# Turning the gathered rows on TensorE instead of by DMA in the expert stage of a mixture-of-experts kernel

## The chip, the cores and the metric

The kernel runs on one core of one Trainium2 chip. The metric is the device time of one execution in microseconds (us).

## The reference

A batch of 32 sequences of 128 tokens with 512 features goes through a cross-attention layer and then a mixture-of-experts layer, each behind a layer norm and with a residual sum. The change touches only the second:

```python
def _moe(x, router_w, w1, w2):              # H=512, I=352, E=8, K=2, T=4096 tokens
    logits = xf @ router_w.T
    topk_vals, topk_idx = jax.lax.top_k(logits, K)
    topk_w = jax.nn.softmax(topk_vals, axis=-1)
    ...
    x_sorted = xf[order // K]
    y1 = jax.lax.ragged_dot(x_sorted, jnp.swapaxes(w1, 1, 2), counts)
    gate, up = jnp.split(y1, 2, axis=-1)
    y_act = jax.nn.silu(gate) * up
    y2 = jax.lax.ragged_dot(y_act, jnp.swapaxes(w2, 1, 2), counts)
    y_pairs = y2[inv] * exp_w[:, None]
    y = y_pairs.reshape(T, K, h).sum(axis=1)

x = x + attention(layernorm(x), mask, ctx)
x = x + _moe(layernorm(x), router_w, w1, w2)
```

Each token goes to two of eight experts. An expert multiplies by a 512 x 704 matrix, takes silu of one half times the other, and multiplies by a 352 x 512 matrix.

## The kernel before

There are two stages, one after the other, each with its instructions written out per engine and ordered by semaphores. The attention stage (about the first 1220 us) also writes the normed rows, as a high and a low f16 part side by side, to `h2_pairs` in HBM, adds each token's number and weight to its experts' lists, and stores the residual sum in the output. It is not touched.

The expert stage (`expert_phase`) works through 71 slots, each 128 list entries of one expert. In every slot `s`:

- SyncE (SP) reads from a table which list tile the slot has and loads it into `lrow` (line 1270). It waits first for `w_row` of the slot four earlier, which frees the buffer. It also waits for the gather of the slot two earlier, and behind the list load it issues the DMA transpose of that slot's rows, `hg` into `hgT` (`turn_rows`, line 1283). In slot 2 it issues the loads of the last four experts' `w2` after that (`load_last_w2`, lines 1252 and 1253).
- GpSimd (POOL) gathers the slot's 128 rows of 1024 f16 values into `hg` with an indirect DMA (`gather`, line 1297), then adds the finished rows of the slot five earlier to the output with another (`add_rows`, line 1310). Such an addition waits until the one before has landed. A small operation on `held` stands ahead of each (lines 1296 and 1309).
- TensorE (PE) multiplies `hgT` by the first matrix in two halves, `inner(s, 0)` (gate) and `inner(s, 1)` (up), of 12 matmuls each (line 1399); the high and low parts make three products of four chunks. Between the halves it transposes the previous slot's activations with six transposes (`turn_inner`, line 1408) into `py`, and after them it does the previous slot's second product, `outer`, of nine matmuls (line 1418).
- ScalarE (ACT) takes the silu (line 1336), rounds the activations to the high f16 part (line 1339) and scales the previous slot's result into `yo` (line 1350). VectorE (DVE) does the product (line 1377), the low part (line 1380), the copies of `py` into `yT` (lines 1384 and 1385) and the row weights `w_row` (line 1370).

`hg`, `hgT`, `lrow` and `yo` have four buffers each (`LB`), the `y1` and `y2` banks of PSUM two each. Ahead of its slots, ACT and DVE convert `w2` of all eight experts to f16 parts, one expert after another (lines 1330, 1331, 1359 and 1361). PE starts `inner` of slot 0 without them, and waits for all eight before it goes on to slot 1:

```python
            inner(s, 1, e)
            if is_first:
                pe.wait_ge(w2_lo.sem, w2_lo.at(Batch(0, 0), 2 * NE))
                pe.wait_ge(w2_hi.sem, w2_hi.at(Batch(0, 0), 2 * NE))
```

`s.shift(k)` is the slot `k` later, `s.par` its parity. An engine's instructions run in the order in which they are written.

Of the kernel before, what the change touches and what calls it, by code (L numbers as in the profile page):

```python
# [19 lines left out]
F32, F32R, F16 = mybir.dt.float32, mybir.dt.float32r, mybir.dt.float16  # L20
# [3 lines left out]
P = 128  # L24
NB = 32
T = NB * P
D = 512
# [4 lines left out]
F = 352  # L32
# [1152 lines left out]
def expert_phase(nc, ctx, dram, keep):  # L1185

    def sb(name, shape, dt):
        return ctx.enter_context(nc.sbuf_tensor(name, shape, dt))

    def ps(name, shape, dt):  # L1190
        return ctx.enter_context(nc.psum_tensor(name, shape, dt))

    def sem(name):
        return keep["semaphores"].enter_context(nc.semaphore(name))

    def ev(name, per=1):
        return Event(sem(name), per)
# [8 lines left out]
    w2s = sb("w2s", [P, NE, KF, 2, D], F16)  # L1206
    lrow = sb("lrow", [P, LB, 2], F32)
    wrow = sb("wrow", [P, 2], F32)
    hg = sb("hg", [P, LB, 2, D], F16)
    hgT = sb("hgT", [P, LB, 2, NC_, P], F16)  # L1210
    sg = sb("sg", [P, F], F32)
    ya = sb("ya", [P, F], F32)
    yp = sb("yp", [P, 2, F], F16)
# [3 lines left out]


    y1 = [[ps(f"y1_{k}{j}", [P, 512], F32) for j in range(2)] for k in range(2)]
    py = ps("py", [P, 8, P], F16)  # L1220
    y2 = [ps(f"y2_{k}", [P, 512], F32) for k in range(2)]

# [2 lines left out]
    w2_hi, w2_lo = ev("w2_hi"), ev("w2_lo")  # L1225
    l_in = Loaded([sem(f"l_in{k}") for k in range(LB)])
    g_in = Loaded([sem(f"g_in{k}") for k in range(LB)])
    g_T = Loaded([sem(f"g_T{k}") for k in range(LB)])
    y_st = Loaded([sem(f"y_st{k}") for k in range(LB)])
    gather_held = ev("gather_held")  # L1230
    add_held = ev("add_held")
    w_row, gate_p, up_p, g_silu, y_a, y_hi, y_lo, y_tp, y_T, y_p, y_o = (
        ev(n) for n in ("w_row", "gate_p", "up_p", "g_silu", "y_a", "y_hi", "y_lo", "y_tp", "y_T", "y_p", "y_o"))
    block = ctx.enter_context(nc.Block())

    def number(eng, table, n, top):

        return eng.value_load(table[0:1, bass.ds(n.n, 1)], min_val=0, max_val=top)
# [10 lines left out]
    @block.sync  # L1249
    def _(sp):  # L1250
        def load_w2(e):
            sp.dma_start(w2f[e % LB][:, 0:2, :], dram["w2a"][e]).then_inc(w2_in[e % LB], 16)  # L1252
            sp.dma_start(w2f[e % LB][0:96, 2, :], dram["w2b"][e]).then_inc(w2_in[e % LB], 16)  # L1253

        def load_last_w2():
            for e in range(LB, NE):
                sp.wait_ge(w2_hi.sem, w2_hi.at(Batch(0, 0), 2 * (e - LB) + 2))
                sp.wait_ge(w2_lo.sem, w2_lo.at(Batch(0, 0), 2 * (e - LB) + 2))
                load_w2(e)

        load_w2(LB - 1)
        sp.wait_ge(tab.sem, tab.at(Batch(0, 0), TAB))

        def step(s, is_first, is_last):
            place = number(sp, ati, s, NE * (T // P) - 1)
            source = dram["list_tiles"][bass.ds(place, 1), :, :].rearrange("a p n -> (a p) n")
            sp.wait_ge(w_row.sem, w_row.at(s.shift(-LB)))
            if s.off >= 2:
                sp.wait_ge(g_in.sem(s.shift(-2)), g_in.at(s.shift(-2)))
            sp.dma_start(lrow[:, s.off % LB, :], source).then_inc(l_in.sem(s), 16)  # L1270
            if s.off >= 2:
                turn_rows(s.shift(-2))
            if isinstance(s.n, int) and s.n == 2:
                load_last_w2()
            if is_last:
                for k in (-1, 0):
                    sp.wait_ge(g_in.sem(s.shift(k)), g_in.at(s.shift(k)))
                    sp.wait_ge(up_p.sem, up_p.at(s.shift(k - LB)))
                    turn_rows(s.shift(k))

        def turn_rows(s):

            sp.dma_start_transpose(hgT[:, s.off % LB, :, :, :].rearrange("p a c n -> p (a c) n"),
                                   hg[:, s.off % LB, :, :].rearrange("p a n -> p (a n)")).then_inc(g_T.sem(s), 16)

        walk(sp, step)


    @block.gpsimd
    def _(pool):  # L1290
        def gather(s):

            pool.wait_ge(l_in.sem(s), l_in.at(s))
            pool.wait_ge(g_T.sem(s), g_T.at(s.shift(-LB)))
            pool.wait_ge(gather_held.sem, gather_held.at(s.shift(-1)))
            pool.tensor_tensor(held[:, 0:1], held[:, 2:3], held[:, 2:3], ALU.add).then_inc(gather_held.sem, 1)  # L1296
            pool.indirect_dma_start(
                out=hg[:, s.off % LB, :, :].rearrange("p a n -> p (a n)"), out_offset=None, in_=dram["h2_rows"],
                in_offset=bass.IndirectOffsetOnAxis(ap=lrow[:, s.off % LB, 0:1].bitcast(I32), axis=0)
            ).then_inc(g_in.sem(s), 16)  # L1300

        def add_rows(s):

            pool.wait_ge(y_o.sem, y_o.at(s))
            pool.wait_ge(w_row.sem, w_row.at(s))
            before = s.shift(-1)
            pool.wait_ge(y_st.sem(before), y_st.at(before))  # L1307
            pool.wait_ge(add_held.sem, add_held.at(before))  # L1308
            pool.tensor_tensor(held[:, 1:2], held[:, 2:3], held[:, 2:3], ALU.add).then_inc(add_held.sem, 1)  # L1309
            pool.indirect_dma_start(  # L1310
                out=dram["out_rows"], out_offset=bass.IndirectOffsetOnAxis(ap=dst[:, s.off % LB:s.off % LB + 1], axis=0),
                in_=yo[s.off % LB][:, :], in_offset=None, compute_op=ALU.add).then_inc(y_st.sem(s), 16)

        def step(s, is_first, is_last):
            gather(s)
            if s.off >= 5:
                add_rows(s.shift(-5))
            if is_last:
                for k in (-4, -3, -2, -1, 0):
                    add_rows(s.shift(k))  # L1320

        walk(pool, step)
        for k in range(SLOTS - LB, SLOTS):
            pool.wait_ge(y_st.sem(Batch(0, k, LB)), y_st.at(Batch(0, k, LB)))

    @block.scalar
    def _(act):
        for e in range(NE):
            act.wait_ge(w2_in[e % LB], 32 * (e // LB) + 32)
            act.activation(w2s[:, e, 0:2, 0, :], w2f[e % LB][:, 0:2, :], ACT.Copy, scale=WS).then_inc(w2_hi.sem, 1)  # L1330
            act.activation(w2s[0:96, e, 2, 0, :], w2f[e % LB][0:96, 2, :], ACT.Copy, scale=WS).then_inc(w2_hi.sem, 1)

        def step(s, is_first, is_last):
            act.wait_ge(gate_p.sem, gate_p.at(s))
            act.wait_ge(y_a.sem, y_a.at(s.shift(-1)))
            act.activation(sg[:, :], y1[s.par][0][:, 0:F], ACT.Silu, scale=1 / WS).then_inc(g_silu.sem, 1)
            act.wait_ge(y_a.sem, y_a.at(s))
            act.wait_ge(y_tp.sem, y_tp.at(s.shift(-1)))
            act.activation(yp[:, 0, :], ya[:, :], ACT.Copy).then_inc(y_hi.sem, 1)  # L1339
            if not is_first:  # L1340
                expert_out(s.shift(-1))
            if is_last:
                expert_out(s)

        def expert_out(s):

            act.wait_ge(y_p.sem, y_p.at(s))
            act.wait_ge(w_row.sem, w_row.at(s))
            act.wait_ge(y_st.sem(s), y_st.at(s.shift(-LB)))
            act.activation(yo[s.off % LB][:, :], y2[s.par][:, :], ACT.Copy, scale=wrow[:, s.par:s.par + 1]  # L1350
                           ).then_inc(y_o.sem, 1)

        walk(act, step)
# [35 lines left out]

    @block.tensor  # L1390
    def _(pe):
        def inner(s, j, e):
            if j == 0:
                pe.wait_ge(g_T.sem(s), g_T.at(s))
            n = 0
            for a, z in TERMS:
                for c in range(NC_):
                    w = w1s[:, bass.ds(e * NC_ + c, 1), z, j * F:(j + 1) * F].rearrange("p a n -> p (a n)")
                    i = pe.matmul(y1[s.par][j][:, 0:F], hgT[:, s.off % LB, a, c, :], w, start=(n == 0), stop=(n == 11))  # L1399
                    n += 1  # L1400
            i.then_inc((gate_p, up_p)[j].sem, 1)

# [20 lines left out]

        def step(s, is_first, is_last):
            d = s.shift(-1)
            e = number(pe, exi, s, NE - 1)
            inner(s, 0, e)
            if not is_first:
                turn_inner(d)
            inner(s, 1, e)  # L1430
            if is_first:
                pe.wait_ge(w2_lo.sem, w2_lo.at(Batch(0, 0), 2 * NE))
                pe.wait_ge(w2_hi.sem, w2_hi.at(Batch(0, 0), 2 * NE))
            else:
                outer(d, number(pe, exi, d, NE - 1))
            if is_last:
                turn_inner(s)
                outer(s, number(pe, exi, s, NE - 1))
# [90 lines left out]
```

## Time and profile before

| | |
|---|---|
| time, median of 3 runs | 1680.19 us (1679.25 to 1686.63) |
| the profiled execution's own time | 1686.63 us |
| its span in the profile | 1684.9 us |
| mean granted TensorE clock | 0.932 |
| PE busy | 1449.5 us (86%) |
| DVE busy | 1021.8 us (61%) |
| ACT busy | 952.9 us (57%) |
| POOL busy | 824.4 us (49%) |

All times on the trace count from the start of the span. Busy times of PE are of pipelined matmuls, of which each overlaps the next, so the distance from the start of one group to the start of the next tells more than the duration of one matmul. "issue" is time in which an engine waited for nothing that the profile shows. "SPq" and "POOLq" are the sequencers that issue DMAs.

### The profile page before, as it was taken

To read this page: it belongs to the slowest core of one execution; us is meant where nothing else is said; L and a number is where in the kernel's file an instruction comes from. 1 tells how busy PE (TensorE), PEld (TensorE's weight loads), DVE (VectorE), ACT (ScalarE), POOL (GpSimd) and SP (SyncE) were. 2 spreads that over 40 slices of the span, in tenths; PEclk is the share of its full clock that TensorE was granted. 3 is DMA by queue.
4 is the path that set the end of the run, shared out by engine and by line. 5 is a ranking of instruction groups with operands and counts; after the bars stand their busy time and mean duration, and the time that the engine had idled before them with its cause. 6 is when DMAs were issued, how large, how long until landed. Compare 5 with 4: busy or idle time off the path is not lost. (4 is left out here: it accounts for less than half of the span.)

```text
span 1684.9 us, 45174 instructions
## 1 busy us (share of the span) xinstructions
PE 1449.5 (86%) x16341; PEld 823.6 (49%) x16342; DVE 1021.8 (61%) x2755; ACT 952.9 (57%) x1261; POOL 824.4 (49%) x991
## 2 busy tenths in 40 slices
PE   3899958998989988999899998984149999999995
PEld 1455524554545544555455555543026666666663
DVE  5566837787777767787778777864443333333331
ACT  4588836787777766777767777764032222222221
POOL 5354634555445554455545554543134555555552
PEclk9999978999999998999989999988569999999998
DMA  5656736767767567576766766644157778888784
GB/s 177 104 106 141 153 40 109 139 118 122 114 117 146 110 115 116 110 150 105 123 115 124 137 114 122 118 94 105 30 152 131 135 132 132 136 132 140 132 137 56
DMA packets 443094, 201.80 MB, mean 120 GB/s; under 512 B 398192, under 2 KB 402288, under 8 KB 442416
## 3 DMA queue, kind: packets, MB, share of 16 engines
q1 hardware_dynamic: 424784, 162.21, 51.9%
q0 software_dynamic: 18144, 37.31, 13.1%
q8 instruction: 113, 1.85, 0.5%
q14 instruction: 53, 0.43, 0.1%
HBM read 69.61 MB, written 35.72 MB: 63 GB/s over the span
## 5 line engine op out<-in xcount | busy, mean ns | idle before, releaser
L772 DVE TENSOR_REDUCE mx<-md 128x8 f32<-128x1024 f32 x256 | 312.5, 1221 | 157.1 <-PE md L1060 154.4
L631 ACT ACTIVATE pr<-st 128x1024 f32<-128x1024 f32 x256 | 260.9, 1019 | 165.2 <-PE st L1090 118.7
L1399 PE MATMUL y<-w1s,hgT 128*128 x1704 | 280.2, 315 | 40.3 <-DMA hgT<-hg 31.3
L1399 PEld LDWEIGHTS y<-w1s,hgT 128*128 128x128 f16 x1704 | 164.6, 98 | 132.4 <-issue 40.8
L1060 PE MATMUL md<-qkk 64*128 64x128 f16 x2048 | 104.2, 222 | 91.0 <-DMA qkk<-ks 64.5
L1105 PE MATMUL av<-pr,vv 128*17 128x128 f32 x4096 | 169.0, 284 | 7.1 <-ACT pr L631 7.1
L1418 PE MATMUL y<-w2s,yT 128*128 (+1 forms) x639 | 150.3, 379 | 0.9 <-DVE yT L1385 0.9
L600 ACT ACTIVATE md<-msk 128x1024 f32<-128x1024 f32 x128 | 130.5, 1020 | 32.4 <-DVE mx L772 32.2
L1384 DVE COPY yT<-py 128x256 f16<-128x256 f16 x142 | 40.4, 284 | 167.2 <-PE py L1408 167.2
L496 POOL TENSOR_TENSOR part<-part,tg_r 128x128 f32<-128x128 f32 x128 | 52.5, 410 | 178.0 <-DVE part L808 177.6
L608 ACT ACTIVATE st<-msk 128x1024 f32<-128x1024 f32 x128 | 131.7, 1029 | 4.6
L1310 POOL DMA_INDIRECT out<-yo,dst x71 | 117.3, 1652 | 34.3 <-issue 34.2
L1060 PEld LDWEIGHTS md<-qkk 64*128 64x128 f16 x2048 | 62.6, 96 | 142.1 <-issue 97.7
L1339 ACT ACTIVATE yp<-ya 128x352 f16<-128x352 f32 x71 | 35.2, 496 | 161.4 <-DVE ya L1377 161.4
L1105 PEld LDWEIGHTS av<-pr,vv 128*17 128x17 f32 x4096 | 92.3, 99 | 60.8 <-issue 38.6
L1006 PE MATMUL ma<-w_v,cT 128*128 128x512 f16 x384 | 114.4, 460 | 3.3 <-DVE count L875 3.3
L637 ACT ACTIVATE avT<-av 128x512 f32<-128x512 f32 x128 | 75.8, 592 | 66.0 <-PE av L1105 66.0
L1085 PE MATMUL st<-qkk 64*128 64x128 f16 x2048 | 105.3, 225 | 3.8 <-ACT pr L631 2.6
L1006 PE MATMUL ma<-w_q,xT 128*128 128x512 f16 x384 | 93.3, 395 | 16.4 <-DMA xT<-xcs 16.4
L489 POOL TENSOR_TENSOR ohs<-on,ohs 128x512 f16<-128x512 f32 x32 | 37.0, 1156 | 142.8 <-ACT ohs L648 142.8
L1006 PE MATMUL ma<-w_o,oT 128*128 128x512 f16 x384 | 91.8, 390 | 17.1 <-DMA oT<-ohs 17.1
L1090 PE MATMUL st<-mT,hsel 64*128 64x128 bf16 x2048 | 104.8, 225 | 0.0
(188 smaller groups left out, 2751.9 us busy)
## 6 DMA issues: line engine op xcount, KB each, us to landing
wst<-in_w SPq DMA_DIRECT2D x32, 352.0 KB, 3.9
xin<-in_x SPq DMA_DIRECT2D x32, 256.0 KB, 3.3
cin<-in_ctx SPq DMA_DIRECT2D x32, 256.0 KB, 4.1
xres<-in_x SPq DMA_DIRECT2D x32, 256.0 KB, 6.8
h_pairs<-ohs SPq DMA_DIRECT2D x32, 256.0 KB, 2.3
out<-x SPq DMA_DIRECT2D x32, 256.0 KB, 2.7
msk<-in_mask SPq DMA_DIRECT2D x32, 128.0 KB, 2.0
lrow<-lists SPq DMA_DIRECT2D x71, 1.0 KB
```

The costliest lines, as they stand in the source:

```text
L600: act.activation(md[:, :, :, :].rearrange("p r j n -> p (r j) n"), msk[:, n.par, 0, :].unsqueeze(1).to_broadcast([P, 8, P]), ACT.Copy).the ...
L608: act.activation(st[:, :, :, :].rearrange("p r j n -> p (r j) n"), msk[:, n.par, 1, :].unsqueeze(1).to_broadcast([P, 8, P]), ACT.Copy).the ...
L631: act.activation(pr[:, :, :, :], st[:, :, :, :], ACT.Exp).then_inc(p_ex.sem, 1)
L772: dve.tensor_reduce(mx[:, 2 * path:2 * path + 2, 4 * o:4 * o + 4], md[:, :, :, :], AX.X, ALU.max).then_inc(d_max.sem, 1)
L1006: i = pe.matmul(bank[:, 0:cols], xt[:, a, c, :], w[:, c, z, :], start=(n == 0), stop=(n == 11))
L1060: i = pe.matmul(md[:, r, j, :], qkk[rows, 0, slot, j, :], qkk[rows, 1 + path, slot, j, :], start=(path == 1 and j == 0), stop=(j == 3), sk ...
L1085: pe.matmul(st[:, r, j, :], qkk[rows, 1 + path, slot, j, :], qkk[rows, 0, slot, j, :], start=(path == 1 and j == 0), stop=False, skip_grou ...
L1090: i = pe.matmul(st[:, r, j, :], hsel[rows, p:p + 1].to_broadcast([64, P]), mT[rows, n.par, path, :], start=False, stop=(j == 3), skip_grou ...
L1105: i = pe.matmul(av[o % 2][VC * j:VC * j + VW, 2 * path + r, :], vv[:, n.par, path, 8 * o + 2 * j + r, :], pr[:, r, j, :], start=True, stop ...
L1310: pool.indirect_dma_start(out=dram["out_rows"], out_offset=bass.IndirectOffsetOnAxis(ap=dst[:, s.off % LB:s.off % LB + 1], axis=0), in_=yo ...
L1399: i = pe.matmul(y1[s.par][j][:, 0:F], hgT[:, s.off % LB, a, c, :], w, start=(n == 0), stop=(n == 11))
L1418: i = pe.matmul(y2[s.par][:, :], yT[0:fn, a, k, :], w, start=(n == 0), stop=(n == 8))
```

## The change

The rows of a slot are transposed by TensorE into a new PSUM bank `px` and copied by ScalarE into `hgT`, in place of the DMA transpose. `hg` and `hgT` go from four buffers to two. SP's list load no longer waits for the gather two slots earlier, but for the one four slots earlier. GpSimd's gather waits for the transposes of the slot two earlier, and the additions to the output follow three slots behind the gathers instead of five.

```diff
-    hg = sb("hg", [P, LB, 2, D], F16)
-    hgT = sb("hgT", [P, LB, 2, NC_, P], F16)
+    hg = sb("hg", [P, 2, 2, D], F16)
+    hgT = sb("hgT", [P, 2, 2, NC_, P], F16)
...
+    px = ps("px", [P, 8, P], F16)
...
             sp.wait_ge(w_row.sem, w_row.at(s.shift(-LB)))
-            if s.off >= 2:
-                sp.wait_ge(g_in.sem(s.shift(-2)), g_in.at(s.shift(-2)))
+            sp.wait_ge(g_in.sem(s), g_in.at(s.shift(-LB)))
             sp.dma_start(lrow[:, s.off % LB, :], source).then_inc(l_in.sem(s), 16)
-            if s.off >= 2:
-                turn_rows(s.shift(-2))
             if isinstance(s.n, int) and s.n == 2:
                 load_last_w2()
-            if is_last:
-                for k in (-1, 0):
-                    sp.wait_ge(g_in.sem(s.shift(k)), g_in.at(s.shift(k)))
-                    sp.wait_ge(up_p.sem, up_p.at(s.shift(k - LB)))
-                    turn_rows(s.shift(k))
-
-        def turn_rows(s):
-
-            sp.dma_start_transpose(hgT[:, s.off % LB, :, :, :].rearrange("p a c n -> p (a c) n"),
-                                   hg[:, s.off % LB, :, :].rearrange("p a n -> p (a n)")).then_inc(g_T.sem(s), 16)
...
             pool.wait_ge(l_in.sem(s), l_in.at(s))
-            pool.wait_ge(g_T.sem(s), g_T.at(s.shift(-LB)))
+            pool.wait_ge(g_tp.sem, g_tp.at(s.shift(-2)))
...
-                out=hg[:, s.off % LB, :, :].rearrange("p a n -> p (a n)"), out_offset=None, in_=dram["h2_rows"],
+                out=hg[:, s.par, :, :].rearrange("p a n -> p (a n)"), out_offset=None, in_=dram["h2_rows"],
...
             gather(s)
-            if s.off >= 5:
-                add_rows(s.shift(-5))
+            if s.off >= 3:
+                add_rows(s.shift(-3))
             if is_last:
-                for k in (-4, -3, -2, -1, 0):
+                for k in (-2, -1, 0):
                     add_rows(s.shift(k))
...
     def _(act):
+        def rows_turned(s):
+            act.wait_ge(g_tp.sem, g_tp.at(s))
+            act.wait_ge(up_p.sem, up_p.at(s.shift(-2)))
+            act.activation(hgT[:, s.par, :, :, :].rearrange("p a c n -> p (a c) n"), px[:, :, :],
+                           ACT.Copy).then_inc(g_T.sem, 1)
+
         for e in range(NE):
...
+            if e == LB - 1:
+                rows_turned(Batch(0, 0, LB))
...
             act.activation(sg[:, :], y1[s.par][0][:, 0:F], ACT.Silu, scale=1 / WS).then_inc(g_silu.sem, 1)
+            if not is_last:
+                rows_turned(s.shift(1))
             act.wait_ge(y_a.sem, y_a.at(s))
...
     def _(pe):
+        def turn_rows(s):
+            pe.wait_ge(g_in.sem(s), g_in.at(s))
+            pe.wait_ge(g_T.sem, g_T.at(s.shift(-1)))
+            for part in range(2):
+                for c in range(NC_):
+                    i = pe.transpose(px[:, part * NC_ + c, :], hg[:, s.par, part, c * P:(c + 1) * P], ident16[:, :])
+            i.then_inc(g_tp.sem, 1)
+
         def inner(s, j, e):
             if j == 0:
-                pe.wait_ge(g_T.sem(s), g_T.at(s))
+                pe.wait_ge(g_T.sem, g_T.at(s))
...
             d = s.shift(-1)
+            if is_first:
+                turn_rows(s)
             e = number(pe, exi, s, NE - 1)
             inner(s, 0, e)
             if not is_first:
                 turn_inner(d)
             inner(s, 1, e)
+            if not is_last:
+                turn_rows(s.shift(1))
```

## Rows read from the trace of the kernel before

**Rows 1.** Busy time by engine from the second slot's start to PE's last end.

```profile
1251.48:1667.37 415.89, 414.96 (x2745) 250.67 (x2745) 137.51 (x565) 115.72 (x211) 210.75 (x272) 1.00 0.77 129
```

The columns are the stretch, its length, busy time and count of PE, PEld, DVE, ACT and POOL, the granted clock, the DMA engines' busy share and GB/s.

**Rows 2.** Timeline of PE over one slot: start, us, what.

```profile
1405.44 1.95 PE L1399 MATMUL y<-w1s,hgT 128*128 x12
1407.23 0.50 PE L1408 MATMUL py<-ident,yp 128*128 128x128 f16 x6
1407.56 1.95 PE L1399 MATMUL y<-w1s,hgT 128*128 x12
1409.35 2.12 PE L1418 MATMUL y<-w2s,yT 128*128 x9
1411.31 1.95 PE L1399 MATMUL y<-w1s,hgT 128*128 x12
```

**Rows 3.** Groups of PE's weight loads by shape, expert stage.

```profile
L1408 PEld LDWEIGHTS py<-ident,yp 128*128 128x128 f16 x284 | 24.7, 98 | 7.6 <-issue 0.4
```

**Rows 4.** Groups of ACT by shape: a copy of 1024 columns from PSUM.

```profile
L588 ACT ACTIVATE aks<-ma 128x1024 f16<-128x1024 f32 x32 | 32.6, 1018 | 2.6 <-PE ma L1006 1.4 <-DMA qkk<-aks 1.1
```

**Rows 5.** Timeline of DVE and ACT in the same slot.

```profile
1407.76 0.29 DVE L1384 COPY yT<-py 128x256 f16<-128x256 f16 x1 [2.24 <-PE py L1408]
1410.17 0.50 ACT L1339 ACTIVATE yp<-ya 128x352 f16<-128x352 f32 x1 [2.27 <-DVE ya L1377]
1411.51 0.69 ACT L1350 ACTIVATE yo<-y,wrow 128x512 f32<-128x512 f32 x1 [0.84 <-PE y L1418]
```

**Rows 6.** Timeline of POOL: an addition, a gather, the next addition's small operation.

```profile
1411.38 1.59 POOL L1310 DMA_INDIRECT out<-yo,dst  x1 [0.51 <-issue]
...
1413.36 0.98 POOL L1297 DMA_INDIRECT hg<-h_pairs,lrow  x1 [0.15 <-issue]
1416.35 0.19 POOL L1309 TENSOR_TENSOR held<-held 128x1 f32<-128x1 f32 x1 [2.00 <-DMA out<-yo,dst]
```

**Rows 7.** Instructions on `hg`: count, duration, first and last start.

```profile
L1297 POOL DMA_INDIRECT hg<-h_pairs,lrow x71: 967/990/1240, 1230.1 to 1642.2; - x71
L1283 SPq DMA_TRANSPOSE hgT<-hg x71: 1232/1254/2677, 1234.1 to 1646.7; - x71
```

**Rows 8.** Timeline of the expert stage's start, all engines.

```profile
1221.28 1.06 ACT L1330 ACTIVATE w2s<-w_q 128x1024 f16<-128x1024 f32 x1 [17.99 <-PEq L1478]
...
1223.13 10.95 SPq L1270 DMA_DIRECT2D lrow<-lists  x3
...
1229.24 0.69 DVE L1361 SCALAR_TENSOR_TENSOR w2s<-w2f,w2s 96x512 f16<-96x512 f32 x1
...
1235.50 0.51 SPq L1252 DMA_DIRECT2D w_q<-in_w2a  x1
...
1237.03 5.44 PE L1399 MATMUL y<-w1s,hgT 128*128 x24 [31.31 <-DMA hgT<-hg]
...
1248.82 1.28 ACT L1336 ACT_TABLE_LOAD   x1
...
1249.98 0.68 DVE L1361 SCALAR_TENSOR_TENSOR w2s<-w2f,w2s 96x512 f16<-96x512 f32 x1
...
1251.48 3.26 PE L1399 MATMUL y<-w1s,hgT 128*128 x12 [9.01 <-DVE w2s L1361]
```

**Rows 9.** The chain that ended last, its pieces at the start of the stage.

```profile
1230.13 3.42 DMA hg<-h_pairs,lrow
...
1239.16 8.05 DMA w2f<-in_w2b
```

**Rows 10.** Timeline of the end, ACT and then POOL.

```profile
1663.96 0.69 ACT L1350 ACTIVATE yo<-y,wrow 128x512 f32<-128x512 f32 x1 [0.84 <-PE y L1418]
1667.41 0.69 ACT L1350 ACTIVATE yo<-y,wrow 128x512 f32<-128x512 f32 x1 [2.76 <-PE y L1418]
...
1669.67 1.55 POOL L1310 DMA_INDIRECT out<-yo,dst  x1 [0.46 <-issue]
1675.36 1.55 POOL L1310 DMA_INDIRECT out<-yo,dst  x1 [0.46 <-issue]
```

More of the change, by code:

```diff
@@ L1227, in expert_phase @@
     g_in = Loaded([sem(f"g_in{k}") for k in range(LB)])
-    g_T = Loaded([sem(f"g_T{k}") for k in range(LB)])
     y_st = Loaded([sem(f"y_st{k}") for k in range(LB)])
@@ L1231, in expert_phase @@
     add_held = ev("add_held")
-    w_row, gate_p, up_p, g_silu, y_a, y_hi, y_lo, y_tp, y_T, y_p, y_o = (
-        ev(n) for n in ("w_row", "gate_p", "up_p", "g_silu", "y_a", "y_hi", "y_lo", "y_tp", "y_T", "y_p", "y_o"))
+    w_row, g_tp, g_T, gate_p, up_p, g_silu, y_a, y_hi, y_lo, y_tp, y_T, y_p, y_o = (
+        ev(n) for n in ("w_row", "g_tp", "g_T", "gate_p", "up_p", "g_silu", "y_a", "y_hi", "y_lo", "y_tp",
+                        "y_T", "y_p", "y_o"))
     block = ctx.enter_context(nc.Block())
@@ L1398, in inner @@
                     w = w1s[:, bass.ds(e * NC_ + c, 1), z, j * F:(j + 1) * F].rearrange("p a n -> p (a n)")
-                    i = pe.matmul(y1[s.par][j][:, 0:F], hgT[:, s.off % LB, a, c, :], w, start=(n == 0), stop=(n == 11))
+                    i = pe.matmul(y1[s.par][j][:, 0:F], hgT[:, s.par, a, c, :], w, start=(n == 0), stop=(n == 11))
                     n += 1
```

## The prediction

> **What bounds the kernel now.** The change touches only the expert stage, so I split the span at its start and left the attention stage alone. First I read the table of busy times by stretch: from slot 1's first matmul (1251.48) to PE's last end (1667.37) PE is busy 414.96 of 415.89 us at full granted clock, the DMA engines 77% of the time [rows 1]. Then the timeline of PE: a slot runs from 1405.44 to 1411.31, 5.87 us, in groups that follow each other without a gap: 1.79 (`inner` 0), 0.33 (six transposes), 1.79 (`inner` 1) and 1.96 (`outer`) [rows 2]. Seventy slots of 5.87 are 410.9 of the 415.9 us. So TensorE is the bound, and nobody in this stretch waits for a DMA transpose.
>
> A second chain runs nearly as slowly. POOL's next addition starts only when the last has landed: from 1411.38 to the small operation at 1416.35 is 4.97 us, and with 0.19 for that and about half a microsecond of issue the chain takes some 5.7 per slot [rows 6]. At the end it is late: `yo` of slot 69 is ready at 1664.65, its addition starts only at 1669.67, and that of slot 70, ready at 1668.10, at 1675.36 [rows 10]. The lag is under one slot, and `yo` has four buffers, so it never holds PE back.
>
> Outside the two, the stage has a start in which PE waits. `inner` of slot 0 starts at 1237.03, is done in 5.44 us, and PE then waits 9.01 us for the last converted `w2` (1250.66) [rows 8].
>
> **Part 1, eight transposes more on PE per slot.** The six transposes of `turn_inner` have the same form (f16, 128 columns, identity as the moving operand), and take from 1407.23 to 1407.56, or to the hundredth 0.335 us as the other slots repeat it: 56 ns each [rows 2]. Eight cost 0.447 us. They stand between `inner` 1 and `outer`, in a stream with no gap, so they are paid in full: a slot becomes 6.32 us. Slots 1 to 69 have them behind slot 1's start (slot 0's own fall into the wait for `w2`): 69 x 0.447 = **+30.8 us**. From below: nothing, if PE's stream had a hidden gap (rival 4). From above: if the weight loads, 98 ns each [rows 3], were not overlapped, 8 x 98 = 0.784 and 69 x that is 54.1 us. I take 56 ns, because that row is the same instruction in the same stream.
>
> The Trainium skill (TensorE: Matmul & The Clock Gate, Back-to-back issue gap) gives about 81 ns for each pair of weight load and 128-column matmul in a sustained stream. By it the sum would have 69 x 8 x 0.081, an estimate of 44.7 us, in place of 30.8; the measured 56 ns of this stream decides. The same skill (VectorE: DVE Perf Modes, The three transpose paths) has TensorE as the quicker way for a 128 x 128 block and would speak for the change; it prices the transpose alone, and in rows 1 it is TensorE's time that is short.
>
> **Part 2, the copy on ACT.** `px` holds 1024 columns, and the nearest row, a copy of 1024 from PSUM to f16, takes 1.02 us [rows 4]. Counted from a slot's first matmul, the transposes start at 3.91 and end at 4.36; ACT starts 0.20 after a PE group ends (outer's end at 1411.31, `yo` at 1411.51 [rows 2, 5]), so the copy runs from 4.56 to 5.58, and `inner` of the next slot, at 6.32, finds it ready with 0.7 us to spare. Price: nothing; cover gone at a copy of 1.8 us. DVE reads `py` 0.53 after the six transposes start, which fits the same figures [rows 2, 5].
>
> What is queued behind it on ACT: the rounding of `yp`, now at 4.73 to 5.23 [rows 5], slips to 5.6 to 6.1; DVE's low part of 0.5 follows to about 6.7; `turn_inner` wants them at 6.32 + 1.79 = 8.1. Then `yo` at 6.5, when ACT is free again. Nothing.
>
> **Part 3, gathers with two buffers.** The gather of slot s+1 must now have landed at 3.91 in slot s, when PE turns it. On POOL it stands behind the addition of slot s-3. That slot's `yo` is ready 0.20 + 0.69 = 0.89 after the start of slot s-1 [rows 5]; 0.8 later the addition issues (1.7), and the gather 1.98 behind that (3.7) [rows 6]. The last gather of the trace starts at 1642.2 and its transpose, which waits for it, at 1646.7: 4.5 us, between additions and transposes [rows 7]; alone it is 3.42 [rows 9]. So it lands at 8.2 and is wanted at 6.32 + 3.91 = 10.2. Nothing, with 2.0 us to spare. The list load comes two slots ahead and no longer waits for a gather; POOL does not wait for it. The wait for `g_tp` of two slots earlier was met a slot ago.
>
> **Part 4, the start.** Now SP's third list load waits for the first gather until 1233.7, then issues the transpose, and only then, at 1235.50, the last four `w2` [rows 8]. In the new order nothing of that stands before them: they wait for the first conversions alone, of which the last ends at 1229.93 [rows 8], so they are issued from about 1225 to 1230, some 9 us earlier. The last needed 8.05 to land [rows 9]: about 1237. But ACT stops after its fourth expert for the first rows. The first gather starts at 1230.13 and took 3.42 [rows 9]; with `w2` beside it I give it up to twice as long, so 1233.6 to 1237. Eight transposes at a low clock and the copy add 2.2 us: 1236 to 1239. Four experts took from ACT's first at 1221.28 to DVE's last at 1229.93, 8.65 us [rows 8], so the last four end at 1244.5 to 1248, against 1250.66. The other gate, ACT's table load (1.28), silu and the copy of slot 1 behind the conversions, comes out within half a microsecond of it, with PE's first matmul 0.8 behind either. I take **-4 us**; ends 0 (if the early loads delay the gather much more) and -6.
>
> **Part 5, the end.** With PE at 6.32 per slot and the chain of additions at 5.7, the additions keep up, whatever their distance from the gathers. Counted from PE's last end (1667.37), `yo` of slot 69 is ready at -2.7 and its addition starts at -1.9, lands at 3.0, and the last one starts 0.9 later, at 3.9, in place of 1675.36, which is 8.0 [rows 10]. That is **-4 us**; the end nothing, if POOL lags as now.
>
> **The sum:** 30.8 - 4 - 4 = +22.8 us on the profiled execution, span 1684.9 to 1707.7. That execution's own time, 1686.63, is 6.4 above the median 1680.19, which one trace cannot explain; I put the difference on the median: **1703 us**, 1.4% slower.
>
> **The rivals.**
>
> 1. The transposes cost more than those of `turn_inner`. For it: they read a tile that a DMA wrote, and two more switches between transposes and matmuls come into the stream. Against: `turn_inner` pays the switches too. At the full weight load the time is 1680.2 + 54.1 - 8 = 1726. Here the skill's 81 ns would land, at an estimate of 1717.
> 2. The copy arrives late. For it: the wait is new, ahead of `inner`, and has 0.7 us where the old one had slots. Against: the row of 1.02. If the copy took twice as long, PE would wait 0.3 us in every slot, 20 us more: 1723.
> 3. Gathers arrive late. PE's slot can't be shorter than landing time - 0.2 (3.7 + landing - 3.91), so it decides from 6.5 us of landing. At 8.05, the longest landing in the rows, a slot takes 7.8 and the time is 1703 + 69 x 1.5 = 1807. Against it: 4.5 us with transposes in the way, which go.
> 4. Not slower. PE's stream looks full but is paced by something else, such as POOL's additions at nearly the same 5.87, and eight transposes fit into the slack. It decides if PE's real work is 5.4 us a slot or less; then the middle adds nothing and the time is 1680.2 - 8 = 1672. Against it: all groups of a kind are equally long, there is no gap, and the lag of the additions grows to one slot and stays below the four at which it could hold PE. Start and end alone can't do it: PE can't be done with slot 0 before about 1241, so they bring at most 14 us of the 30.8.
>
> **How the numbers follow.** My forecast has 0.77, rivals 1, 2 and 3 0.07, 0.05 and 0.04, rival 4 0.07, split between a full and a half hiding. A measurement here tells 0.5% (8.4 us) from no change. The forecast's own range is 1697 to 1709: the start's 6 us, the end's 4, and the runs' own spread. The range for 8 in 10 reaches to where rivals 1 and 2 act in part, 1694 to 1718. Slower 0.92, within 0.5% 0.05, faster 0.03.
>
> **What would show it.** In the timeline of PE: eight transposes into `px` of 0.45 us between `inner` 1 and `outer`, a slot of 6.32 and still no gap. ACT's copy of about 1.02 us ends before the next `inner`. Slot 1 starts at 1246 to 1249. POOL's small operation of an addition waits for ACT's `yo` and no longer for the previous addition's landing, and the last addition starts some 4 us after PE's end. No waits of PE for `hg` or `hgT` from slot 1 on. It is wrong if PE shows idle time before line 1399 or before the transposes, if a slot is not within 0.1 us of 6.32, or if PE had a gap before that no record shows.

## The result and the profile after

The changed kernel takes 1706.81 us (median of 6 runs, 1702.99 to 1715.72) against 1680.63 us (6 runs, 1678.61 to 1686.63) before: ratio 1.0156, 95% interval [1.0128, 1.0184], or 26 us more (21.5 to 30.9). It is slower, by 1.6%, and the interval is clear of no change.

The profiled execution of the changed kernel took 1692.2 us, with a span of 1690.4 us. That is below all six timed runs, and most of it lies outside what was changed: the expert stage starts at 1204.28 in this trace and at 1221.28 in that of before [rows 8]. So all comparisons of traces below are made from ScalarE's first conversion of `w2`, which opens the expert stage, to the end of the span. This is the table of busy times by stretch of the changed kernel, for its start (to slot 1's first matmul), its middle (to PE's last end) and its end; the columns are those of [rows 1].

```profile
1204.28:1230.52 26.24, 8.00 (x41) 4.69 (x41) 14.65 (x19) 15.77 (x21) 8.61 (x8) 0.57 0.52 168
1230.52:1677.53 447.01, 446.08 (x3297) 281.62 (x3297) 137.54 (x565) 178.39 (x280) 207.56 (x275) 1.00 0.47 81
1677.53:1690.40 12.87, 0.01 (x1) 0.00 (x0) 0.00 (x0) 0.69 (x1) 1.73 (x2) 0.63 0.29 38
```

The same stretches before were 30.20, 415.89 and 17.53 us, together 463.62 [rows 1, 8, 10]. Now they are 26.24, 447.01 and 12.87, together 486.12. The start gains 4.0, the middle loses 31.1, the end gains 4.7: +22.5 us, inside the interval of the timed runs. PE was busy 99.8% of the middle before and is so again, with 552 more matmuls in it. The DMA engines' share fell from 0.77 to 0.47, and the middle is none the shorter for it.

The timeline of PE over one slot shows where the 31 us are. Its counterpart is [rows 2].

```profile
1402.71 1.95 PE L1405 MATMUL y<-w1s,hgT 128*128 x12
1404.50 0.50 PE L1414 MATMUL py<-ident,yp 128*128 128x128 f16 x6
1404.84 1.95 PE L1405 MATMUL y<-w1s,hgT 128*128 x12
1406.63 0.61 PE L1395 MATMUL px<-ident,hg 128*128 128x128 f16 x8
1407.07 2.12 PE L1424 MATMUL y<-w2s,yT 128*128 x9
1409.03 1.95 PE L1405 MATMUL y<-w1s,hgT 128*128 x12
```

The eight transposes of line 1395 stand in the stream from 1406.63 to 1407.07, and all else is as long as it was. A slot is 6.32 us instead of 5.87.

What follows on ACT, from its timeline; the counterpart of the last two rows is [rows 5]:

```profile
1407.27 1.02 ACT L1319 ACTIVATE hgT<-px 128x1024 f16<-128x1024 f16 x1 [2.11 <-PE px L1395]
1408.19 0.49 ACT L1337 ACTIVATE yp<-ya 128x352 f16<-128x352 f32 x1
1409.23 0.69 ACT L1348 ACTIVATE yo<-y,wrow 128x512 f32<-128x512 f32 x1 [0.55 <-PE y L1424]
```

The copy ends at 1408.29, 0.7 us before the next slot starts. All of PE's waits in the expert stage after the change, from the list of who waited for whom (total, times, longest):

```profile
PE px L1395 <- DMA hg<-h_pairs,lrow: 29.4, 1, 29.4
PE y L1405 <- ACT hgT L1319: 3.5, 2, 2.2
PE y L1424 <- DVE yT L1383: 0.9, 1, 0.9
```

The first wait is for the first gather, the second for the copies of slots 0 and 1. Only the third falls in the middle, as defined above: it is the last `outer`'s, at the very end, and PE waited 0.9 us there before too. POOL, whose additions waited for the previous landing [rows 6], now waits for ACT's `yo` (69 times; twice, the last addition among them, still for a landing). Its last additions, from its timeline (counterpart [rows 10]):

```profile
1669.46 1.57 POOL L1298 DMA_INDIRECT out<-yo,dst  x1
...
1675.24 1.55 POOL L1298 DMA_INDIRECT out<-yo,dst  x1 [0.16 <-issue]
...
1680.78 1.55 POOL L1298 DMA_INDIRECT out<-yo,dst  x1 [0.46 <-issue]
```

The last starts 3.3 us after PE's end; before it was 8.0.

### The profile page after: what moved, and what is told of

It reads as the page before. It is cut to its first block and busy times, and to the rows that moved or that the text cites. A ratio compares the mean times of both kernels' runs of the same rounds, so it can differ in the third digit from the quotient of the medians.

```text
span 1690.4 us, 46452 instructions
## 1 busy us (share of the span) xinstructions
PE 1481.5 (88%) x16909; PEld 855.0 (51%) x16910; DVE 1018.6 (60%) x2755; ACT 1016.4 (60%) x1332; POOL 818.1 (48%) x991
## 5 line engine op out<-in xcount | busy, mean ns | idle before, releaser
L1319 ACT ACTIVATE hgT<-px 128x1024 f16<-128x1024 f16 x71 | 72.6, 1023 | 154.1 <-PE px L1395 154.1
L1298 POOL DMA_INDIRECT out<-yo,dst x71 | 113.1, 1593 | 17.0 <-issue 9.4
L1297 POOL TENSOR_TENSOR held<-held 128x1 f32<-128x1 f32 x71 | 13.7, 193 | 215.0 <-ACT yo L1348 208.8
```

The costliest lines, as they stand in the source:

```text
L1298: pool.indirect_dma_start(out=dram["out_rows"], out_offset=bass.IndirectOffsetOnAxis(ap=dst[:, s.off % LB:s.off % LB + 1], axis=0), in_=yo ...
```

## The experiments

Timed kernels have a ratio to the kernel before, measured on the same chip in turn. Those without a ratio were executed once, and there the stretches of the trace decide: the start (from ScalarE's first conversion to slot 1's first matmul, unless said otherwise), the middle (to PE's last end) and the end.

**The transposes alone.** The kernel before, with eight transposes on TensorE in every slot but the last. The DMA transposes stay, so this adds half of the change and takes nothing away.

```diff
+    px = ps("px", [P, 8, P], F16)
...
             inner(s, 1, e)
+            if not is_last:
+                for k in range(8):
+                    pe.transpose(px[:, k, :], ident16[:, :], ident16[:, :])
```

> The kernel before, with eight transposes of the identity added on TensorE in each slot but the last, behind inner 1; their result is not used, and the DMA transposes stay. Theory (TensorE's stream has no gap, each transpose costs 56 ns): a slot takes 5.87 + 0.45 = 6.32 us, the start (ScalarE's first conversion to slot 1's first matmul) stays at 30.2 us, from PE's last end to the span's end it is some 13 us in place of 17.5 because the additions keep up; the time is 1680.6 + 30.9 - 4 = 1707. Rival 4 (something else paces the slots, such as the chain of additions): a slot stays at 5.87 us and the time at 1680. Rival 1 (a transpose costs its whole weight load of 98 ns): a slot of 6.65 us and 1730.

Measured: ratio 1.0121 [1.0084, 1.0159]. Start, middle and end in the table of stretches:

```profile
1211.46:1241.77 30.31, 5.56 (x32) 3.33 (x33) 14.89 (x19) 14.23 (x19) 9.13 (x8) 0.61 0.59 171
1241.77:1689.76 447.99, 447.05 (x3297) 281.75 (x3297) 137.90 (x565) 115.55 (x211) 211.61 (x274) 0.99 0.65 120
1689.76:1703.10 13.34, 0.01 (x1) 0.00 (x0) 0.00 (x0) 0.69 (x1) 1.73 (x2) 0.67 0.30 39
```

The middle is 448.0 us, within 1 us of the changed kernel's 447.0. The start has not moved (30.3). The end fell to 13.3 although the additions are still five slots behind: with slots of 6.32 us the additions keep up. The time falls a little short of the forecast (about 20 us more instead of 26), with the interval reaching to 26.7. The three stretches give more than both, 491.6 us, which is 28.0 above before; the execution traced, 1704.91 us, was the longest of the four, and why the two measures differ the runs do not tell. For the middle the trace is plain. Rival 4 falls: the transposes were not hidden. So does rival 1: they cost 56 ns and not 98, here on the identity and in the changed kernel on a tile that a DMA wrote.

**All of the change but seven of the eight transposes.** In the changed kernel, from slot 1 on, only the first block of the rows is transposed; seven eighths of the turned rows are left out of the computation.

```diff
-            for part in range(2):
-                for c in range(NC_):
+            few = not (isinstance(s.n, int) and s.n == 0)
+            for part in range(1 if few else 2):
+                for c in range(1 if few else NC_):
```

> The changed kernel with one transpose per slot instead of eight from slot 1 on; seven eighths of the turned rows are left out of the computation. Everything else of the change stays. Theory (the loss is the transposes' own time on TensorE): a slot takes 5.87 + 0.06 = 5.93 us, the start stays at 26 us, and the end is 13 to 15 us, so from ScalarE's first conversion to the span's end it takes 460 us against 463.6 of the kernel before and 486.1 of the changed one. Rival (the loss comes from the new waits, the copy or the gathers behind nearer additions): a slot stays above 6.2 us.

Measured, the stretches:

```profile
1206.27:1233.35 27.08, 7.14 (x33) 4.05 (x34) 14.63 (x19) 15.72 (x21) 10.17 (x8) 0.56 0.50 162
1233.35:1655.60 422.25, 420.68 (x2814) 255.18 (x2814) 137.54 (x565) 178.44 (x280) 207.29 (x275) 0.99 0.50 86
1655.60:1668.50 12.90, 0.00 (x1) 0.00 (x0) 0.00 (x0) 0.69 (x1) 1.73 (x2) 0.63 0.27 38
```

Together 462.2 us, 1.4 less than before; a slot takes 5.93 us (1450.54 to 1456.47 in the timeline of PE). The middle is 24.8 us shorter than with all eight, 69 x 7 x 56 ns being 27.0; 1.0 of the missing 2.2 us is in TensorE's first groups, since the first two of slot 1 took 3.70 and 2.79 us here and 3.57 and 1.95 there. With slots of 5.93 us and no wait of PE for any of them in the middle, the copy, the new waits and the gathers with two buffers cost nothing per slot. What the change loses is the transposes' own time.

**The copy's cover.** ScalarE reads `px` twice, the first time into an unused tile.

```diff
+            act.activation(spare[:, :, :], px[:, :, :], ACT.Copy)
             act.activation(hgT[:, s.par, :, :, :].rearrange("p a c n -> p (a c) n"), px[:, :, :],
                            ACT.Copy).then_inc(g_T.sem, 1)
```

> The changed kernel with ScalarE reading px twice in every slot, first into a tile that nothing uses and then into hgT. Theory (the copy's cover ends 1.76 us after its start, and the second of two ends 1.94 to 2.04 after the first starts): TensorE waits 0.3 to 0.4 us before inner of every slot, and a slot takes 6.6 to 6.7 us. Rival (the copy is hidden whatever its length): 6.32 us.

Measured: timeline of PE, the ends of two slots, and of ACT between them.

```profile
1450.45 1.96 PE L1407 MATMUL y<-w1s,hgT 128*128 x12 [0.18 <-ACT hgT L1321]
...
1457.12 1.96 PE L1407 MATMUL y<-w1s,hgT 128*128 x12 [0.18 <-ACT hgT L1321]
```

```profile
1455.02 1.02 ACT L1320 ACTIVATE spare<-px 128x1024 f16<-128x1024 f16 x1 [2.11 <-PE px L1397]
1455.94 1.02 ACT L1321 ACTIVATE hgT<-px 128x1024 f16<-128x1024 f16 x1
```

The slot is 6.67 us, 0.35 longer. The second copy ends at 1456.96, and PE starts 0.16 later. The wait sits in front of `inner`, as rival 2 said, and appears only because the copy is doubled: its cover is 0.7 us deep.

**The gathers' cover.** The changed kernel with the additions two slots behind.

```diff
-            if s.off >= 3:
-                add_rows(s.shift(-3))
+            if s.off >= 2:
+                add_rows(s.shift(-2))
```

> The changed kernel with the additions two slots behind the gathers instead of three, so that the gather of slot s+1 stands behind the addition of slot s-2, one slot later than now. Theory (prediction's Part 3: a gather issues 3.7 us after the start of the slot in which its addition's yo is made ready, and lands about 4.1 us later, and is wanted at 3.9 us): the gather lands at 7.8 us in the slot that wants it at 3.9, TensorE waits 3.9 us for it in each slot and a slot takes 3.7 + 4.1 + 6.32 - 3.91 = 10.2 us; with 70 slots the time is about 1700 + 270 = 1970. Rival (the gather has more cover than this, since POOL needn't wait for the addition): a slot below 8 us.

Measured: 2060.54 us; the middle and two slots in the timelines of PE and POOL.

```profile
1228.27:2045.76 817.49, 578.43 (x3297) 319.00 (x3297) 137.48 (x565) 178.64 (x280) 208.51 (x276) 0.83 0.26 44
```

```profile
1454.02 0.62 PE L1395 MATMUL px<-ident,hg 128*128 128x128 f16 x8 [3.33 <-DMA hg<-h_pairs,lrow]
1454.92 3.12 PE L1424 MATMUL y<-w2s,yT 128*128 x9 [0.28 <-issue]
```

```profile
1449.91 0.99 POOL L1285 DMA_INDIRECT hg<-h_pairs,lrow  x1 [0.16 <-issue]
```

The gather issues at 1449.91 and PE turns it at 1454.02: 4.1 us, as expected, and PE waits for it in every slot. The slot is 11.7 us (817.5 / 70), above the 10.2 of the expectation. The granted clock over the stretch was 0.83: in the slot shown the transposes behind the wait take 0.90 us instead of 0.45 and the nine matmuls of `outer` 2.91 instead of 1.96 (start to start). That is 1.4 us, about the 1.5 that are missing. Rival 3's mechanism exists; it lies one slot away.

**Where the start's gain is from.** The changed kernel, with the last `w2` loads held back until the first copy.

```diff
             if isinstance(s.n, int) and s.n == 2:
+                sp.wait_ge(g_T.sem, g_T.at(Batch(0, 0, LB)))
                 load_last_w2()
```

> The changed kernel, but SyncE waits for ScalarE's first copy of turned rows before it issues the last four loads of w2, which then start some 12 us later. Theory (the 4 us gained at the start come from the earlier loads): the start, from ScalarE's first conversion to slot 1's first matmul, grows from 26.2 to about 33 us, slots and end as in the changed kernel. Rival (the start is gained because the DMA transpose and its queue are gone, or by the order on ScalarE): it stays near 26.2 us.

Measured, the start:

```profile
1210.65:1240.82 30.17, 7.62 (x40) 4.54 (x41) 14.89 (x19) 16.11 (x21) 9.29 (x8) 0.61 0.50 154
```

It is back at the 30.2 us of before, so the earlier loads are the gain. It did not reach 33: the first gather, without those loads beside it, landed 3.31 us after its issue, and the loads came 9.7 us later than in the changed kernel and not 12. In the changed kernel the chain that ended last shows the other side:

```profile
1209.07 9.91 DMA hg<-h_pairs,lrow
```

From issue to landing the first gather takes 9.9 us there; POOL's instruction alone is 4.13 of it, beside DVE's conversions, and 5.8 pass from its end to the landing, where 2.4 passed before.

The size of the gain is partly chance. In every trace one POOL instruction takes some 4 us while DVE makes its first conversions. Before, it was the small operation ahead of the first gather; in the trace of the changed kernel it was the gather itself:

```profile
1225.82 4.16 POOL L1296 TENSOR_TENSOR held<-held 128x1 f32<-128x1 f32 x1 [14.28 <-DMA lrow<-lists]
1209.07 4.13 POOL L1285 DMA_INDIRECT hg<-h_pairs,lrow  x1
```

Two further kernels, described above and below, have the start of the changed kernel, but with the 4 us on the small operation: the one with additions two slots behind (first line) and the one with five (second line). A third, the kernel before with additions three slots behind, has the start of before, but with the 4 us on the gather (third line):

```profile
1201.03:1228.27 27.24, 7.50 (x41) 4.49 (x41) 14.64 (x19) 15.79 (x21) 7.32 (x6) 0.58 0.51 161
1203.59:1231.24 27.65, 6.82 (x40) 4.25 (x41) 14.63 (x19) 15.82 (x21) 10.40 (x8) 0.61 0.52 159
1200.34:1229.35 29.01, 5.20 (x25) 2.86 (x25) 14.89 (x19) 14.27 (x19) 8.62 (x8) 0.62 0.60 179
```

So like against like the gain is 30.2 - 27.2 or 27.7, or 29.0 - 26.2: 2.5 to 3.0 us. About 1 us of the 4.0 goes with where the 4 us of POOL fell in that one execution.

**Where the end's gain is from.** The changed kernel with the additions five slots behind, as before.

```diff
-            if s.off >= 3:
-                add_rows(s.shift(-3))
+            if s.off >= 5:
+                add_rows(s.shift(-5))
```

> The changed kernel with the additions to the output five slots behind the gathers, as before, in place of three. Theory of the prediction (the 4 us at the end come from slots of 6.32 us, at which the additions keep up whatever their distance): slot 6.32 us, and 12.9 us from PE's last end to the span's end as in the changed kernel. Rival (an addition behind five gathers stands behind the gather's new wait for the transposes, so POOL is late by up to a slot, and the end is longer): 16 to 18 us.

Measured, middle and end, and POOL's timeline over one round:

```profile
1231.24:1678.33 447.09, 446.15 (x3297) 281.78 (x3297) 137.47 (x565) 178.64 (x280) 204.60 (x273) 1.00 0.47 81
1678.33:1694.80 16.47, 0.00 (x0) 0.00 (x0) 0.00 (x0) 0.69 (x1) 3.46 (x4) 0.63 0.25 32
```

```profile
1452.41 0.19 POOL L1284 TENSOR_TENSOR held<-held 128x1 f32<-128x1 f32 x1 [2.65 <-PE px L1395]
1453.06 0.99 POOL L1285 DMA_INDIRECT hg<-h_pairs,lrow  x1 [0.45 <-issue]
...
1454.45 1.59 POOL L1298 DMA_INDIRECT out<-yo,dst  x1 [0.16 <-issue]
```

The rival is right: the end is 16.5 us. POOL holds the gather until PE has turned the rows two slots earlier, and the addition behind it waits too. With two buffers of `hg`, 3.6 of the 4.7 us gained at the end hang on the smaller distance.

**The kernel before, start improved.** One edit: the last `w2` loads move from slot 2 to slot 1, ahead of the wait for the first gather.

```diff
-            if isinstance(s.n, int) and s.n == 2:
+            if isinstance(s.n, int) and s.n == 1:
                 load_last_w2()
```

> The kernel before with one edit: SyncE issues the last four loads of w2 in slot 1 instead of slot 2, ahead of its wait for the first gather. Theory (the start is gated by when w2 lands and is converted, not by how rows are turned): the start shrinks from 30.2 us to 23 to 26, slots stay at 5.87 us, end as before, time 1680.6 - 5 = 1675. Rival (early loads delay the first gather and transpose as much as they gain): start 30 us and no change.

Measured: 1652.44 us against 1660.19, ratio 0.9945 [0.9907, 0.9983]. The trace (of an execution of 1661.57 us, the longest of seven), to slot 0's first matmul, from there to PE's last end, and the end:

```profile
1204.42:1224.81 20.39, 0.00 (x0) 0.01 (x1) 13.72 (x15) 13.50 (x17) 8.40 (x6) 0.50 0.72 216
1224.81:1644.57 419.76, 418.69 (x2769) 252.96 (x2769) 139.12 (x570) 116.29 (x213) 208.84 (x276) 1.00 0.70 130
1644.57:1659.80 15.23, 0.00 (x1) 0.00 (x0) 0.00 (x0) 0.69 (x1) 3.11 (x3) 0.59 0.26 34
```

Slot 0 starts later (20.4 us in place of 15.8), as its gather lands 8.06 us after its issue, beside the loads, in place of 3.42. But then PE runs through into slot 1 without the 9 us wait, and slot 1 starts some 25.5 us after the first conversion in place of 30.2. Together 455.4 us, 8.2 less than before, of which 2.3 are at the end; why the end is shorter was not looked into. This kernel is faster than the kernel before by half a percent, and so than the changed one, with which it was not timed in turn.

**The kernel before, additions nearer.** Three slots behind, the change's distance, with the DMA transpose kept.

```diff
-            if s.off >= 5:
-                add_rows(s.shift(-5))
+            if s.off >= 3:
+                add_rows(s.shift(-3))
```

> The kernel before with one edit: additions three slots behind the gathers instead of five. Theory (additions are late at the end because their chain, 5.7 us, hardly gains on slots of 5.87 us and starts late behind the first list loads): with the smaller distance it starts earlier, and the end shrinks from 17.5 to 13 to 16 us; time 1677 to 1680. Rival (gathers now stand behind later additions and come late): waits of TensorE for hgT and a slot over 5.87 us.

Measured: ratio 1.0234 [1.0194, 1.0275]. The middle, and PE at a slot's start:

```profile
1229.35:1686.88 457.53, 424.27 (x2745) 250.76 (x2745) 137.52 (x565) 115.67 (x211) 207.32 (x274) 0.99 0.63 118
```

```profile
1465.32 1.99 PE L1399 MATMUL y<-w1s,hgT 128*128 x12 [1.60 <-DMA hgT<-hg]
```

The end is 12.6 us, but PE waits for `hgT` 32 times beyond the first gather's. My expectation had the end and not the waits; the rival is right. The three stretches are 35.5 us longer than before (the change: 22.5), so this is dearer than the whole change. The edit puts each gather behind a later addition; the waits are what the trace shows, the way to them was reasoned.

**Both edits.** `w2` in slot 1 and additions three slots behind.

> The kernel before with both edits, early w2 loads and additions three slots behind. Theory: the gains at start and end add up, with slots of 5.87 us; start 23 to 26 us, end 13 to 16, time 1672. Rival: one of them is given back as waits for hgT, no faster than 1680.

Measured: ratio 1.0196 [1.0167, 1.0225]. The start's gain remains (slot 0 at 19.99 us), and the waits eat it, as the rival said: PE waits 33 times for `hgT` beyond the first time, 35 us in all.

**`w2` in slot 1 and additions four slots behind.**

```diff
-            if s.off >= 5:
-                add_rows(s.shift(-5))
+            if s.off >= 4:
+                add_rows(s.shift(-4))
```

> The kernel before with the last w2 loads in slot 1 and the additions four slots behind the gathers instead of five. Theory (with the DMA transpose a gather must land and be turned some 12.3 us after the start of the slot in which it issues; three slots behind leaves it two slots, 11.7 us, and it came late, four behind leaves it three, 17.6 us): slots of 5.87 us, start as in the kernel with early w2 loads (6 us shorter), end 13 to 15 us, ratio to the kernel before 0.994. Rival (any nearer addition delays the gathers): waits for hgT and a slot over 5.9 us, no faster than before.

Measured: ratio 1.0012 [0.9978, 1.0046]. The middle from slot 0 on, and the transposes' landing times (min, median, max):

```profile
1226.56:1654.25 427.69, 420.82 (x2769) 252.71 (x2769) 138.59 (x569) 116.42 (x212) 208.93 (x277) 1.00 0.84 128
```

```profile
DMA to landing us min/median/max: 2.7/5.1/9.2
```

The end is 13.2 us, 2 less than with five, and the middle 7.9 longer. My cover of 5 us was counted with a median landing. PE waits six times for `hgT` beyond the first (1.04, 1.02 and 0.84 us are among them), and the transposes in front of these three landed after 8.62, 9.00 and 8.49 us by the chain that ended last. With `w2` in slot 1 and five slots the median landing was 2.8 us and the longest 5.0, so the smaller distance itself made the landings longer; by what way, no run tells. With the DMA transpose, five slots are worth their longer end.

## Why the prediction was right

The direction, the time (1703 forecast, 1706.81 measured) and the main term came out as forecast. The term for the start was right by some luck, and one statement on the end was wrong.

1. *TensorE is the bound and its stream has no gap.* Shown from both sides: adding only the transposes gives the changed kernel's middle, and taking seven of eight out of the changed kernel gives back 24.8 of 31.1 us.
2. *56 ns per transpose, +30.8 us.* Measured +31.1 in the middle. The eight transposes take 0.44 to 0.45 us. The upper end of 98 ns did not apply: weight loads overlapped here as those of `turn_inner` do. The Trainium skill (TensorE: Matmul & The Clock Gate, Back-to-back issue gap) states about 81 ns per pair of weight load and matmul; the trace, with 56 ns, does not agree, and the measurement decides.
3. *The copy costs nothing, with 0.7 us to spare.* It took 1.02 us and ended 0.7 before it was wanted; doubled, it cost 0.35 us a slot, where the prediction had 0.3.
4. *The gather costs nothing, with 2 us to spare.* No wait for a gather in the middle, and a landing of 4.1 us (median) where I had taken 4.5. One slot less and it became the bound.
5. *The start gains 4 us.* Measured 4.0 in the one trace, 2.5 to 3.0 when starts are compared in which POOL's 4 us fell on the same instruction; shown to come from the earlier `w2` loads. In the trace the gather was issued 4.8 us after the first conversion and took 9.9, together 14.7, where I had 8.9 and 3.4 to 6.8, together 12.3 to 15.7: two misses that cancel. The copy of slot 1 ended at 1229.69 and the last conversion of `w2` at 1229.67, so the two gates were equal, as I had said. But PE did wait 2.2 us for `hgT` in front of slot 1, and the prediction's list of signs had no such wait from slot 1 on.
6. *The end gains 4 us.* Measured 4.7 (3.3 us from PE's end to the last addition, 3.9 forecast; slot 69's addition followed its `yo` after 0.42 us, where I had 0.8 without a row for it). The step that failed is "the additions keep up, whatever their distance from the gathers". At five slots the changed kernel's end is 3.6 us longer, because with two buffers the gather ahead of each addition waits for PE. With four buffers and slots of 6.32 us it held (13.3 us).
7. *The sum.* +22.8 forecast, +22.5 in the traces. The timed median is 3.7 us above that, inside its interval; what that rest is, the runs do not tell.

The size of a late gather in my expectation was low (10.2 us a slot, 11.7 measured): when TensorE waits for one in every slot, its granted clock also falls (0.83 over the middle), which I had left out.

## What to carry to other kernels

An engine that is busy 99.8% of a stretch pays in full for every instruction moved onto it, and the price can be read off a row of the same form: time from group start to group start, not the duration of one matmul. Nobody waited for the DMA transposes, though the DMA engines were busy 77% of the time; taking all 71 away bought nothing in the middle, and their work cost 31 us on TensorE. The gains that came with the change were those of order at the edges, and one of them, done alone, made a kernel faster than both. Before a distance between queued operations is shortened, do not count the cover with the median landing: at four slots the landings themselves grew to 9.2 us, beyond the longest seen at five in the same kernel. And a gain of a few microseconds read from one trace wants a second trace of the same start.

## What the runs showed of the hardware

- The attention stage, whose instructions are the same in all kernels, ended at 1197.2 to 1221.3 us in the 12 traces taken. A single execution of this program can't show a change of less than 20 us by its total; stretches of one stage can, to about 1.5 us: the start of the changed kernel took 26.2, 27.2 and 27.7 us in three kernels in which its instructions are the same.
- Loads of 2.8 MB issued beside the first gather stretched the time from the end of POOL's instruction to the landing: 2.3 or 2.4 us without them, 5.8 to 6.3 with them (the changed kernel and those with additions two and five slots behind).
- In each of the 12 traces one POOL instruction issued during DVE's first conversions of `w2` took 3.9 to 4.2 us and ended within 0.3 us of the last of them: the small operation on `held` in ten (0.2 us elsewhere), the gather's instruction in two (0.97 elsewhere). That the conversions hold it up was not tested.
- TensorE idle for 3.4 us (mean) in each slot of 11.7 had a granted clock of 0.83, against 1.00 in the same stage without the waits.
- The additions land after 4.9 us (median) both beside DMA transposes, at a DMA share of 0.77, and without them, at 0.47.
